# Fetching and multiplying the first three F steps chunk by chunk, with the adapter table after them

**Profile.** One profiled execution on the slowest core, in us unless ns is written; L12 is line 12 of the kernel. 1 busy time (PEld: TensorE's weight loads), 2 busy tenths in 40 slices (PEclk: granted clock), 3 DMA queues, 4 the chain that ended last, 5 costly groups with the idle time before them and its releaser, 6 DMA issues.

```text
span 284.2 us, 4112 instructions
## 1 busy us (share of the span) xinstructions
PE 273.6 (96%) x1458; PEld 232.5 (82%) x1458; DVE 137.5 (48%) x227; ACT 107.2 (38%) x178; POOL 75.2 (26%) x96
## 2 busy tenths in 40 slices
PE   6879999999999999999999989999999999999985
PEld 4559988888888888889988867788888888888863
DVE  1437678544344434543637497442443443413364
ACT  3444468324414414431536325143243244121610
POOL 2567232221121132320020498602202200000011
PEclk9999999999999999999999999999999999999995
DMA  5998726563173175530040430522421434000004
GB/s 169 328 371 226 247 93 210 178 205 143 37 217 129 37 235 198 181 138 2 0 150 0 148 111 2 166 87 82 145 106 44 148 89 169 0 0 1 2 0 148
DMA packets 14224, 35.10 MB, mean 123 GB/s; under 512 B 2276, under 2 KB 7012, under 8 KB 14212
## 3 DMA queue, kind: packets, MB, share of 16 engines
q1 hardware_dynamic: 11348, 26.72, 27.9%
q0 software_dynamic: 2864, 8.22, 9.3%
HBM read 32.84 MB, written 2.10 MB: 123 GB/s over the span
## 4 chain that ended last, share of the span: by engine, by line
PE 93%; DMA 3%; SPq 2%; DVE 1%; ACT 1%; issue 0%; DVEq 0%
PE down_ps L760 10%; PE down_ps L761 9%; PE down_ps L762 9%; PE up_ps L760 8%; PE up_ps L761 8%; PE gate_ps L760 8%; PE gate_ps L762 8%; PE up_ps L762 8%; PE gate_ps L761 8%; DMA w_raw<-w_in 3%; PE td_ps L760 3%; PE td_ps L762 3%; PE td_ps L761 3%; PE aux_ps L896 1%; PE down_ps L919 1%; PE down_ps L918 1%
## 5 line engine op out<-in xcount | busy, mean ns | idle before, releaser
L568 DVE TENSOR_TENSOR w_lo<-w_raw,w_hi 128x512 fp32r<-128x512 f32 (+2 forms) x47 | 44.1, 938 | 51.0 <-ACT ad_hi L398 36.2
L398 ACT ACTIVATE w_hi<-w_raw 128x512 fp32r<-128x512 f32 (+2 forms) x47 | 37.4, 797 | 42.8 <-PE down_ps L762 33.6
L347 POOL DMA_INDIRECT b_raw<-b_tab,idx x44 | 43.6, 990 | 24.6 <-POOL idx L343 14.6
L398 ACT ACTIVATE act_hi<-act_f 128x512 fp32r<-128x512 f32 x22 | 13.9, 631 | 69.9 <-DVE act_f L665 69.9
L665 DVE TENSOR_TENSOR act_f<-up_ps,silu 128x512 f32<-128x512 f32 x20 | 13.8, 690 | 47.1 <-issue 40.3
L760 PE MATMUL down_ps<-act_hi,w_hi 128*128 128x512 f32 x88 | 34.5, 392 | 0.0
L761 PE MATMUL down_ps<-act_lo,w_hi 128*128 128x512 f32 x88 | 34.5, 392 | 0.0
L762 PE MATMUL down_ps<-act_hi,w_lo 128*128 128x512 f32 x88 | 34.2, 389 | 0.0
L760 PE MATMUL gate_ps<-x_hi,w_hi 128*128 128x512 f32 x80 | 31.5, 394 | 1.8 <-DVE w_lo L568 1.8
L760 PE MATMUL up_ps<-x_hi,w_hi 128*128 128x512 f32 x80 | 31.6, 395 | 0.0
L343 POOL TENSOR_TENSOR idx<-idx,two_chunks 128x2 int32<-128x2 int32 x18 | 4.2, 233 | 102.6 <-DVE b_lo L568 102.6
(11 more groups left out here) (150 smaller groups left out, 550.9 us busy)
## 6 DMA issues: line engine op xcount, KB each, us to landing
w_raw<-w_in SPq DMA_DIRECT2D x19, 768.0 KB, 4.3
a_raw<-a_tab SPq DMA_DIRECT2D x23, 152.0 KB, 2.7
x_raw<-x_t SPq DMA_DIRECT2D x2, 1024.0 KB, 7.6
a_raw<-a_tab POOLq DMA_DIRECT2D x9, 152.0 KB, 5.3
x_raw<-x_t SPq DMA_DIRECT2D x4, 256.0 KB, 3.7
w_raw<-w_in SPq DMA_DIRECT2D x2, 512.0 KB, 7.6
out_t<-x_raw SPq DMA_DIRECT2D x2, 512.0 KB, 7.0
out_t<-down SPq DMA_DIRECT2D x4, 256.0 KB, 2.2
```

The costliest lines, as they stand in the source:

```text
L347: pool.indirect_dma_start(b_raw[st.slot][:, g, :], None, b_tab[:, :], bass.IndirectOffsetOnAxis(ap=at[:, g:g + 1], axis=0)).then_inc(b_loa ...
L398: return nc.scalar.activation(dst, src, ACT.Copy)
L568: return nc.vector.tensor_tensor(dst, src, raw(head), ALU.subtract)
```

**Old kernel.**

- time, median of 3: 286.23 us
- span of the profiled execution: 284.2 us (the lowest of the three timed runs is 286.0 us)
- TensorE matmuls busy: 273.6 us (96%), 1458 instructions
- VectorE busy: 137.5 us (48%)
- ScalarE busy: 107.2 us (38%)
- GpSimd busy: 75.2 us (26%)
- DMA: 35.10 MB, mean 123 GB/s

**Task.**

```python
# x: (32, 32, 512); W_gate, W_up: (1376, 512); W_down: (512, 1376)
# A_*: (16 adapters, 16, in), B_*: (16 adapters, out, 16)
def lora_add(base, inp, A, B):
    t = einsum('bri,bni->bnr', A[idx], inp)
    return base + einsum('bor,bnr->bno', B[idx], t) * 0.5
gate = lora_add(x @ W_gate.T, x, A_gate, B_gate)
up = lora_add(x @ W_up.T, x, A_up, B_up)
act = silu(gate) * up
y = lora_add(act @ W_down.T, act, A_down, B_down)
scores = softmax(y @ router_weight.T + router_bias)   # 64 experts
topk_w, topk_idx = top_k(scores, 8)
out = x + y * topk_w.sum() + scatter(topk_w) @ expert_bias
```

**Change tried.** The base products of steps 0, 1 and 2 are run chunk by chunk. `x` and the weights of all three steps are fetched in that order, in pieces of 128 partitions; step 2's weights go to `down` and, split, to the second block's x buffers, which are unused at this time. ScalarE issues the weights' first chunk. GpSimd's fetches of A rows wait until the weights of chunk 2 have landed. The first product runs hi·hi, then hi·lo, then lo·hi for both matrices, each as its operand is there. The A product stands after the ninth of the twelve base products; before it stood after the ninth too (four of step 0, four of step 1, one of step 2).

```diff
+        late_loaded = [sem(f"late_loaded{c}") for c in range(HC)]
+        early_raw = (w_raw[0], w_raw[1], flat(down[:, 1:3, :]))
+        early_s = [[w_s[0][k], w_s[1][k], flat(x_s[1][k][:, 0:2, :])] for k in range(2)]
...
         @block.sync
-            sp.dma_start(adapter_sb[:, :], adapter).then_inc(adapter_loaded, 16)
             for c in range(HC):
                 sp.dma_start(x_raw[:, c:c + 1, :], x_t[:, c:c + 1, 0:BT]).then_inc(first_loaded[c], 16)
-                sp.dma_start(w_raw[0][:, c * GU:(c + 1) * GU], w_in[0, :, c * GU:(c + 1) * GU]).then_inc(first_loaded[c], 16)
+                if c == 0:
+                    sp.dma_start(adapter_sb[:, :], adapter).then_inc(adapter_loaded, 16)
+                    continue
+                sp.dma_start(*early_w(0, c)).then_inc(first_loaded[c], 16)
+                for j in range(1, EARLY):
+                    sp.dma_start(*early_w(j, c)).then_inc(late_loaded[c], 16)
...
-            sp.dma_start(w_raw[1][:, 0:HC * GU], w_in[1, :, 0:HC * GU]).then_inc(gu_early[0], 16)
             sp.wait_ge(adapter_loaded, 16)
             load_a(0, 4, a_early[0])
-            sp.wait_ge(early_lo, HC)
-            sp.dma_start(w_raw[0][:, 0:HC * GU], w_in[2, :, 0:HC * GU]).then_inc(gu_early[1], 16)
             load_a(4, A_SYNC - 4, a_early[0])
...
         @block.gpsimd
             pool.wait_ge(adapter_loaded, 16)
+            pool.wait_ge(late_loaded[HC - 2], 32)
             load_a(ROWS, 4, a_early[1])
             load_a(ROWS + 4, 4, a_early[1])
             load_a(A_SYNC, ROWS - A_SYNC, a_early_rest)
...
         @block.scalar
+            act.dma_start(*early_w(0, 0)).then_inc(first_loaded[0], 16)
+            for j in range(1, EARLY):
+                act.dma_start(*early_w(j, 0)).then_inc(late_loaded[0], 16)
...
             for c in range(HC):
                 act.wait_ge(first_loaded[c], 32)
-                act_copy(x_s[0][0][:, c, :], x_raw[:, c, :])
-                act_copy(w_s[0][0][:, c * GU:(c + 1) * GU], w_raw[0][:, c * GU:(c + 1) * GU]).then_inc(early_hi, 1)
-            for j in range(1, EARLY):
-                act.wait_ge(gu_early[j - 1], 16)
-                if j == 2:
-                    act.wait_ge(early_used, 1)
-                act_copy(w_s[j % 2][0][:, 0:HC * GU], w_raw[j % 2][:, 0:HC * GU]).then_inc(early_hi, 1)
+                act_copy(x_s[0][0][:, c, :], x_raw[:, c, :]).then_inc(early_hi, 1)
+                for j in range(EARLY):
+                    if j == 1:
+                        act.wait_ge(late_loaded[c], 32)
+                    act_copy(early_s[0][j][:, chunk(c)], early_raw[j][:, chunk(c)]).then_inc(early_hi, 1)
...
         @block.vector
+            def early_split(c):
+                dve.wait_ge(early_hi, PIECES * c + 1)
+                sub(x_s[0][1][:, c, :], x_raw[:, c, :], x_s[0][0][:, c, :]).then_inc(early_lo, 1)
+                for j in range(EARLY):
+                    dve.wait_ge(early_hi, PIECES * c + j + 2)
+                    sub(early_s[1][j][:, chunk(c)], early_raw[j][:, chunk(c)], early_s[0][j][:, chunk(c)]).then_inc(early_lo, 1)
...
         @block.tensor
+                def w_part(j, c):
+                    pe.wait_ge(early_lo, PIECES * c + j + 2)
+                    for m in range(MATS):
+                        three(gu_bank(Step(0, j), m)[:, :], w_early(j, m, c), both(x_s[0], ALLP, c, ALLP), start=(c == 0))
+
+                def w_first():
+
+                    for k, (done, count) in enumerate(((early_hi, 2), (early_lo, 1), (early_lo, 2))):
+                        pe.wait_ge(done, count)
+                        for m in range(MATS):
+                            pe.matmul(gu_bank(Step(0, 0), m)[:, :], w_early(0, m, 0)[k == 2], x_s[0][k == 1][:, 0, :],
+                                      start=(k == 0), stop=False, skip_group_check=True)
...
-                w_parts(0, range(HC))
-                w_parts(1, range(HC))
-                w_parts(2, (0,))
+                w_first()
+                w_part(1, 0)
+                w_part(2, 0)
+                for j in range(EARLY):
+                    w_part(j, 1)
+                for j, c in ((0, 2), (1, 2), (0, 3)):
+                    w_part(j, c)
                 for k, g in enumerate(A_ORDER):
                     pe.wait_ge(agu_lo, k + 1)
...
-                w_parts(2, range(1, HC - 1))
-                b_part(0, 0)
-                b_part(1, 0)
-                b_part(0, 1)
-                b_part(1, 1)
-                w_parts(2, (HC - 1,))
-                b_part(2, 0)
-                b_part(2, 1)
+                w_part(1, 3)
+                w_part(2, 2)
+                for m in range(MATS):
+                    for j in range(2):
+                        b_part(j, m)
+                w_part(2, 3)
+                for m in range(MATS):
+                    b_part(2, m)
```

More of the change, by code:

```diff
@@ L55 @@
 EARLY = 3
+PIECES = EARLY + 1
 RS = 6
@@ L200, in build @@
         first_loaded = [sem(f"first_loaded{c}") for c in range(HC)]
-        gu_early = [sem(f"gu_early{j}") for j in range(1, EARLY)]
-        early_used = sem("early_used")
+        late_loaded = [sem(f"late_loaded{c}") for c in range(HC)]
         early_hi = sem("early_hi")
@@ L267, in raw, with flat, chunk, early_w @@
             return tile.bitcast(F32)
+        def flat(rows):
+            return rows.rearrange("p h n -> p (h n)")
+        early_raw = (w_raw[0], w_raw[1], flat(down[:, 1:3, :]))
+        early_s = [[w_s[0][k], w_s[1][k], flat(x_s[1][k][:, 0:2, :])] for k in range(2)]
+        def chunk(c):
+            return slice(c * GU, (c + 1) * GU)
+        def early_w(j, c):
+            return early_raw[j][:, chunk(c)], w_in[j, :, chunk(c)]
         block = ctx.enter_context(nc.Block())
@@ L671, in _ @@
             nc.vector.memset(raw(ones[:, :]), 1.0).then_inc(ones_ready, 1)
+            def early_split(c):
[4 more added lines that the diff above has]
+                    sub(early_s[1][j][:, chunk(c)], early_raw[j][:, chunk(c)], early_s[0][j][:, chunk(c)]).then_inc(early_lo, 1)
             for c in range(HC):
[L673 to L676, removed]
+                early_split(c)
             dve.wait_ge(rows_loaded, 32)
@@ L680, in _ @@
             nc.vector.tensor_tensor(idx_base[:, :], rows_sb[:, :], lane_sb[:, :].to_broadcast([P, GROUPS]), ALU.add).then_inc(idx_ready, 1)
[L681 to L684, removed]
             split_agu(0)
@@ L815, in first_steps, with w_early @@
             def first_steps():
[L817 to L820, removed]
+                def w_early(j, m, c):
+                    at = slice(c * GU + m * P, c * GU + (m + 1) * P)
+                    return [early_s[k][j][:, at] for k in range(2)]
+                def w_part(j, c):
[5 more added lines that the diff above has]
+                        pe.wait_ge(done, count)
                         for m in range(MATS):
-                            last = w_x(0, m, st.slot, gu_bank(st, m), c)
-                        if j == 0 and c == HC - 1:
-                            last.then_inc(early_used, 1)
+                            pe.matmul(gu_bank(Step(0, 0), m)[:, :], w_early(0, m, 0)[k == 2], x_s[0][k == 1][:, 0, :],
+                                      start=(k == 0), stop=False, skip_group_check=True)
                 def b_part(j, m):
```

**Predicted.** TensorE, busy 96% of the span, was taken as the bound. The possible 5.4 us gain would be lost to later A rows, and late B rows would add 2.2 + 0.7, about 3 us: 289.2 us, range 286.8 to 291.5.

**Outcome.** The edit cost 2.3% of the run time.

The changed kernel took 292.6 us, the median of four runs (292.3 to 292.68), against 286.12 us (285.49 to 287.29) for the kernel before on the same chip. The ratio is 1.0226 with a 95% interval of 1.0193 to 1.0259: about 6.5 us slower. The span of the profiled execution is 290.8 us, against 284.2.

The account below looks back on a forecast made before the run.

Parts of the forecast that it names:

- the direction: Whole kernel: predicted slower, chance 0.81, against 0.07 for the same and 0.12 for faster.
- What TensorE would win: Kernel start: idle time on TensorE goes, nine base products run from about 5.4 to 17.7 us, 5.4 us possible.
- When the A rows go out: GpSimd's queue: first table transfer near 10.3 us instead of 5.42, group 1's last near 16.8 instead of 11.9.
- an arrival near 8 us: Weights of chunk 2: last transfer issued near 5 us on SyncE, estimated to land near 8 us.
- four register reads in 2.25 us: GpSimd, after chunk 2's weights land: four reads take the 2.25 us idle ahead of the second batch.
- How long they take to land: Last table of group 1, issued near 16.8 us: at least 3.8 us to landing.
- the forecast start of the adapter products: After group 1's landing and one split on ScalarE and VectorE: near 23 us, as before, so the whole gain is gone.
- A term that did not come: Step 1's B rows near 30.3 us, not 25.33; B products near 33.8, not 31.61, plus 0.7 us wait for the second matrix.
- the forecast loss: At the B products: 2.2 + 0.7, about 3 us more, carried to the end by a gapless rest.

**Why the prediction was wrong: the direction was right, the size too small.**

The forecast was 289.2 us, between 286.8 and 291.5; the kernel took 292.6 us against 286.12, 6.5 us slower where 3 were forecast.

**The cause.** GpSimd's fetches of the adapter's A rows, and the register reads that each needs, were put behind the arrival of the weights of chunk 2. TensorE finished its first nine base products at 18.2 us and then stood still for 10.0 us, because the last A row of the first group to be used landed at 25.8 us and two splits followed. That is shown both ways: with such a wait alone put into the kernel before, the time was 292.77 us, 1.0177 times the kernel before on the same chip; with the wait alone taken out of the changed kernel it was 286.04 us, 0.9958 times.

**What TensorE would win.** It was said that the idle time ahead of the base products (1.43 us, a small gap, 2.96 us) would go and that the nine products would be done at 17.7 us. They were done at 18.2, with 0.17 us of wait in all: right. The gain of 4.9 us was then spent waiting.

**When the A rows go out.** It was said that the first would go out near 10.3 us, from an arrival near 8 us and four register reads in 2.25 us. The weights landed at 9.23 us, 4.3 us after their issue, where the estimate allowed 3: 1.2 us of the miss. The first read began at 9.3 us, and the first fetch came 3.3 us after it, at 12.62; before, 2.2 and 5.42 us, nearly the same distance. The 2.25 us was the idle time ahead of the second batch, and that leaves out the part of its reads that overlaps with the fetches before: from the second batch's first read, at 14.4 us, to its first fetch, at 17.25, it is 2.8 us. The very first read is longer too, 0.51 us instead of 0.29. This is the other 1.1 us. So the last row of the group went out at 19.1 us instead of the forecast 16.8: 2.3 us of the miss. The reads themselves weigh: with the wait kept and all nine reads done ahead of it, the fetches ended at 15.8 us instead of 20.8 and the kernel took 286.57 us, 0.9971 times the kernel before on the same chip. The Trainium skill, "DMA: Bandwidth & Descriptors", section "Latency and other measured facts", gives about 600 ns as the floor of such a load. The trace has less: a load's own record is 0.29 us in the median and 0.51 at most, and one read follows the other every 0.54 us with the register arithmetic between them; the measurement decides.

**How long they take to land.** This is the step that failed most: "with at least 3.8 us to landing" the sum took the shortest landing of the kernel before. The last row took 6.7 us, 2.9 more. The 3.8 us was a row that SyncE fetched; GpSimd's nine rows took 4.0 to 5.9 us in the kernel before, and this very row, the last of its group, 5.3. The landings of GpSimd's rows in the kernel before:

```profile
DMA to landing us min/median/max: 4.0/5.3/5.9
```

So 1.5 us of the 2.9 is the choice of the row. The other 1.4 us came with the new place: moved back, the row's transfer fell together with 1.1 MB that SyncE fetches from 16 to 20 us (masks, down weights, router, biases). With those held back this row landed in 2.6 us and the slowest in 3.7, and the adapter products started at 24.45 us instead of 28.22. The Trainium skill, "DMA: Bandwidth & Descriptors", section "Issuing engines are not separate DMA queues", says that transfers started by any engine run on the same 16 DMA engines and interleave; this run agrees, since SyncE's queue alone was changed and GpSimd's rows came sooner. The two misses, 2.3 and 2.9 us, make up the distance from the forecast start of the adapter products, near 23 us, to 28.2.

**A term that was left out.** After 10 us of idle time the granted clock was at half (1.2 GHz; 0.50 of full in the stretch from 26 to 28 us), and the first 16 of the 48 adapter products, of 256 columns each, took 0.21 us each instead of 0.12. From their start to the first B product 10.16 us passed, before 8.50: 1.66 us. With matmuls put into the idle time it was 8.60 us and the kernel took 291.23 us. The Trainium skill, "TensorE: Matmul & The Clock Gate", section "Part 1: The HAM clock gate", calls half rate the state of an idle array; the trace agrees, with the clock of 0.50 at the end of the idle time.

**A term that did not come.** The B rows, gathered behind the A rows on the same queue, were to make the B products wait a further 2.9 us. They didn't: the split of step 1's B rows began at 29.56 us without a wait, while TensorE was still busy with adapter products that had themselves started late. Both hang on the same queue, and the later of the two counts. So the forecast loss rested on a term that did not come, and the terms that did come had been put at nothing; that the direction was right is partly luck. The B rows do show once the A rows are in time: without the wait, TensorE waited 0.84, 0.50 and 1.84 us behind the adapter products in the profiled execution, which was the slowest of its ten.

So the right sum is 5.1 us (adapter products later) plus 1.7 us (half clock), 6.8 us against the measured 6.5; the forecast had nothing for either, and 2.9 us for the B rows.

**Why the order alone brings so little.** With the wait away the changed order reached 286.04 us, a ratio of 0.9958 (0.9926 to 0.999), though up to 4.8 us of idle time could go. Part of it is seen in the trace: the adapter numbers arrive 2.1 us later, and waits for B rows take the place of the old ones, the last of them followed by some 3 us at half clock. The base products also ended at 19.05 us there, and not at 18.2, with no wait that the profile shows: the first product began at 6.02 us instead of 5.67, and its first three matmuls came 0.43 us apart instead of 0.23 (as far as at half clock, though the profile gives 1.00 there). With the wait kept and SyncE's later fetches held back they came the same way, so this isn't due to the missing wait; its cause stays open. With the numbers fetched first as well, the time was 285.21 us, ratio 0.9969 (0.9941 to 0.9997), with 1.2 us of waits left in the profiled execution, the fastest of its ten. Single executions of these kernels differ by up to 4 us (283.68 to 287.28 in the last one). In the kernel before this goes with the mean granted clock: of 19 executions the two at a clock of 0.974 took 289.05 and 289.63 us, the four at 0.989 and 0.990 took 285.64 to 286.43. In the changed kernel without its wait it doesn't (two executions at 0.984 took 285.59 and 288.1 us). What lowers the clock in one execution and not in another stays open; so does how much of the gain the B rows take in the median.

**What to carry to other kernels.**

When a transfer is delayed to let others pass, price its whole path to its user: the waits, the register reads behind the wait, the queue order behind it, and the traffic it will now meet. Take the landing of the same transfer on the same queue, not the shortest of all; here that was 5.3 us against 3.8, and with new traffic beside it 6.7. And a gap that appears on TensorE costs more than its length if it is long enough for the granted clock to fall.

Reads of registers that need only a small table can be done ahead of a wait for something larger. Here the nine reads ran from 4.4 to 9.3 us, while the weights were on their way, and the kernel went from 1.0226 to 0.9971 times the kernel before.

**What the runs showed of the hardware.**

- Transfers of one size (152 KB) from the same tables landed in 2.1 to 6.9 us; holding back another engine's transfers alone brought the slowest from 6.9 to 3.7 us, and that of one row, issued at 19.1 and at 19.4 us, from 6.7 to 2.6 us.
- From the first of four register reads to the first fetch behind them GpSimd took 3.2 to 3.3 us in the first batch, in each of three kernels (2.2 to 5.42 in the kernel before, 9.3 to 12.62 in the changed one, 4.3 to 7.58 us without its wait), and 2.8 us in the changed kernel's second batch (14.4 to 17.25). The idle time ahead of that batch, 2.25 us, is shorter, as its reads begin under the last fetch.
- How long a wait lowers the clock was not the same each time. The kernel before kept the full clock over a wait of 2.96 us, in its profiled execution. With the register reads ahead of the wait, one of 3.02 us was followed by 256-column products at 0.21 us from 22.5 us on (a mean granted clock of 0.74 from 20 to 25 us). In the changed kernel without GpSimd's wait, one of 1.84 us, with two of 0.84 and 0.50 us in the 6.1 us ahead of it, was followed by a clock of 0.50 from 39 to 41 us.
- Nor did the time at half clock grow with the wait: after a wait of 10.03 us 16 of the 256-column products were slow (28.22 to 31.80 us), after one of 7.08 us, in the kernel before with the wait put in, 27 were (27.25 to 33.17 us).
